# Fifteen matmuls on constant data on TensorE between the weight transposes and the first projections of a full attention

## The chip, the cores and the metric

One core of a Trainium2 chip runs the whole program. The metric is the time of one execution on the device in microseconds (us), the median of several runs; a lower time is better. A separate profiled execution gives the trace.

## What is computed

A chain of four layers on an input of shape 2 x 64 x 48 x 48 in fp32: a local attention over 7 x 7 windows, three passes of a full attention with a 3 x 3 convolution, a channel attention with a feed-forward part, and a selective-scan (Mamba) layer. The part around the change is the beginning of the second layer:

```python
def conv1x1(x, w, b):
    return jnp.einsum('nchw,oc->nohw', x, w) + b[None, :, None, None]
def _unit(x, w1, b1, a1, w2, b2, a2, w3, b3, a3, wc, bc):
    e1 = prelu(conv1x1(x, w1, b1), a1)          # queries
    e2 = prelu(conv1x1(x, w2, b2), a2)          # keys
    asm = prelu(conv1x1(x, w3, b3), a3)         # values
    q = e1.reshape(N, C, H * W).transpose(0, 2, 1)
    k = e2.reshape(N, C, H * W)
    score = jax.nn.softmax(jnp.matmul(q, k), axis=2)
    v = asm.reshape(N, C, H * W).transpose(0, 2, 1)
    att = jnp.matmul(score, v).transpose(0, 2, 1).reshape(N, C, H, W)
    return jax.nn.gelu(conv3x3(att, wc, bc), approximate=False)
res = x
for _ in range(DEPTH):                          # DEPTH = 3
    res = _unit(res, ...)
x = x + res
```

## The kernel before

The program is written by hand for each engine, with semaphores. Five stages follow one another (`stage`, L109 to L118): local attention, full attention, channel attention, feed-forward, Mamba. A stage holds one or more blocks. At the end of a block every engine drains its own work and all of them meet; after the last block of a stage the semaphores are cleared and all engines meet once more (L117, L118).

The stage `local_attention` ends with a block (from L540) in which TensorE (PE) turns 10 weight matrices (L548) and then the nine taps of the convolution's weights (L550), four PSUM banks going round; VectorE (DVE) copies each result to SBUF (L556, L560, L561). DVE makes two copies per tap, so PE is through before DVE is.

The stage `full_attention` begins with a block in which each engine sets up its own part. DVE zeroes and splits biases and weights (L911 to L932), then splits the input `stream` into a high and a low part `x_hl`, six chunks of 384 columns: L935 for the high part, L938 for the low part. PE waits for the weights and constants, and then goes through the list FIRST: six key projections, six query projections, three value projections. A key or query job is three matmuls of 384 columns (L797 to L799), a value job one of 384 columns and twelve of 64 (L786, L791). Each job then goes through ScalarE (ACT, L879), DVE (`full`, L999) and GpSimd (POOL, a cast and a subtraction: L1072 and L1074 for keys, L1079 and L1081 for queries, L1067 and L1069 for values). Jobs take turns on two PSUM banks, and `full` holds two jobs, so DVE may not write job n before POOL is through with job n-2. After the jobs come 22 products of queries with keys (L703), each reduced to its row maximum by DVE (L945), a small transposition of these maxima (L710), and then the loop over key tiles, with scores (L726, L727), the exponential on ACT, and the weighing of values (L743, L744). PSUM bank 7, which the change writes, is first used by the weighing (L744).

The stationary and moving operands that the change uses are there in both blocks: `ident` (an identity matrix) and `stream` (the result of the local attention, which nobody writes in these two blocks until much later).

Of the kernel before, what the change touches and what calls it, by code (L numbers as in the profile page):

```python
# [39 lines left out]

DEPTH = 3
A1 = H + 2
TAPS = 9
PASSES = DEPTH * B
GROUPS = PASSES * NCH
# [28 lines left out]
def program(nc, io, out):  # L74
    with ExitStack() as ctx:
        def sb(name, shape, dt=F32):
            return ctx.enter_context(nc.sbuf_tensor(name, shape, dt))
# [3 lines left out]
        for name, width in (("wq0", P), ("wk0", P), ("wv0", P), ("w1dup", P), ("w2dup", P), ("w3dup", P), ("wqk2", 2 * P),  # L81
                            ("wp2", P), ("wv2", P), ("ones64", P), ("heads", P), ("ones16", P)):
            T[name] = sb(name, [P, width])
        T["wconv"] = sb("wconv", [P, TAPS, P])
        T["win2"] = sb("win2", [P, NH, P])
        T["wout2"] = sb("wout2", [P, NH, P])
        T["wdw"] = sb("wdw", [P, NH, TAPS])
        T["win3"] = sb("win3", [P, 2 * DI])
# [10 lines left out]
        T["slopes"] = sb("slopes", [P, 3])  # L99

        stage(nc, local_attention, io, T)
        stage(nc, full_attention, T)
        stage(nc, channel_attention, T)
# [61 lines left out]
def local_attention(nc, io, T, sem):  # L165
# [5 lines left out]
    with ExitStack() as ctx:  # L171
        def sb(name, shape, dt=F32):
            return ctx.enter_context(nc.sbuf_tensor(name, shape, dt))

        PS, ident, stream = T["PS"], T["ident"], T["stream"]
        nat = {n: sb("nat_" + n, [P, P]) for n in ("wq0", "wk0", "wv0", "w1dup", "w2dup", "w3dup", "wq2", "wk2", "wp2")}
        nat["w_in"] = sb("nat_in", [P, NH, P])
        nat["w_out"] = sb("nat_out", [P, NH, P])
        nat["conv"] = sb("nat_conv", [P, C * TAPS])
        xpad = sb("xpad", [P, WP, WP])  # L180
# [32 lines left out]
        with nc.Block() as block:  # L213
            @block.sync
            def _(sp):
                sp.wait_ge(zeroed, len(zero_tiles))
                for dst, src in first:
                    sp.dma_start(dst, src).then_inc(loaded, 16)
# [19 lines left out]
            @block.vector  # L238
            def _(dve):
                for t in zero_tiles:  # L240
                    dve.memset(t[:], 0.0).then_inc(zeroed, 1)
                for t in zero_later:
                    dve.memset(t[:], 0.0)
                dve.memset(k[:].bitcast(F32), 0.0)
                dve.wait_ge(loaded, 16 * len(first))
                for t in grouped:
                    for j in range(1, 4):
                        dve.tensor_copy(t[j * GROUP:j * GROUP + CQ, :], t[0:CQ, :]).then_inc(copied, 1)
                for n, (_, dst) in enumerate(turns):
                    dve.wait_ge(turned, n + 1)  # L250
                    dve.tensor_copy(dst[:], PS[:, n, 0:P]).then_inc(evac, 1)

            @block.tensor
            def _(pe):
                pe.wait_ge(made, 1)
                pe.wait_ge(loaded, 16 * len(first))
                pe.wait_ge(copied, 3 * len(grouped))
                for n, (src, _) in enumerate(turns):
                    pe.transpose(PS[:, n, 0:P], src[:], ident[:]).then_inc(turned, 1)
# [280 lines left out]
        with nc.Block() as block:  # L540
            @block.tensor
            def _(pe):
                taps = nat["conv"][:].rearrange("o (i t) -> o t i", t=TAPS)
                for n in range(len(turns) + TAPS):
                    if n >= 4:
                        pe.wait_ge(w_copied, n - 3)
                    if n < len(turns):
                        pe.transpose(PS[:, n % 4, 0:P], turns[n][0], ident[:]).then_inc(w_turned, 1)  # L548
                    else:
                        pe.transpose(PS[0:C, n % 4, 0:P], taps[:, n - len(turns), :], ident[:]).then_inc(w_turned, 1)  # L550

            @block.vector
            def _(dve):
                for n, (_, dst) in enumerate(turns):
                    dve.wait_ge(w_turned, n + 1)
                    dve.tensor_copy(dst, PS[:, n % 4, 0:P]).then_inc(w_copied, 1)  # L556
                for t in range(TAPS):
                    n = len(turns) + t
                    dve.wait_ge(w_turned, n + 1)
                    dve.tensor_copy(T["wconv"][0:C, t, :], PS[0:C, n % 4, 0:P])  # L560
                    dve.tensor_copy(T["wconv"][C:P, t, :], PS[0:C, n % 4, 0:P]).then_inc(w_copied, 1)  # L561
# [14 lines left out]
def full_attention(nc, T, sem):  # L576

    with ExitStack() as ctx:
        def sb(name, shape, dt=F32):
            return ctx.enter_context(nc.sbuf_tensor(name, shape, dt))  # L580

        PS, ident, stream = T["PS"], T["ident"], T["stream"]
# [14 lines left out]
        att_q = sb("att_q", [P, TRIPLE, C])  # L597
        att = [sb(f"attn{b}", [P, A1, A1], F32R) for b in range(B)]
        neg = sb("neg1", [P, 2, CH])
# [87 lines left out]
        with nc.Block() as block:  # L687
            @block.tensor
            def _(pe):
                pe.wait_ge(S["bias"], 2)  # L690
                pe.wait_ge(S["wsplit"], 3)
                pe.wait_ge(S["consts"], 4)
# [613 lines left out]
def feed_forward(nc, T, sem):  # L1306
# [3 lines left out]
    with ExitStack() as ctx:  # L1310
        def sb(name, shape, dt=F32):
            return ctx.enter_context(nc.sbuf_tensor(name, shape, dt))
# [3 lines left out]
        ln = LayerNorm(nc, T, sem, sb, "ln2_", stream, xn, T["ln2w"], T["ln2b"], xc, sq)  # L1316
        hid = sb("hid", [P, NHID, A1, A1])
        diag = sb("diag", [P, NH, len(PE_TAPS), P])
# [579 lines left out]
```

## Time and profile before

| | us |
|---|---|
| median of 3 runs (lowest, highest) | 1848.39 (1838.39, 1852.66) |
| the profiled execution's own time | 1837.99 |
| its span, from the first to the last instruction | 1836.2 |
| busy: PE, DVE, ACT, POOL | 1571.7, 1297.5, 1030.7, 1006.9 |
| mean granted clock of PE | 0.895 |

Times in the trace count from the first instruction. A granted clock of 1.00 is 2.4 GHz, of 0.50 is 1.2 GHz. The busy time of PE contains modelled ends of pipelined matmuls, and at a lower clock the same matmuls are busy for longer.

### The profile page before, as it was taken

To read this page: it belongs to the slowest core of one execution; us is meant where nothing else is said; L and a number is where in the kernel's file an instruction comes from. 1 tells how busy PE (TensorE), PEld (TensorE's weight loads), DVE (VectorE), ACT (ScalarE), POOL (GpSimd) and SP (SyncE) were. 2 spreads that over 40 slices of the span, in tenths; PEclk is the share of its full clock that TensorE was granted. 3 is DMA by queue.
4 is the path that set the end of the run, shared out by engine and by line. 5 is a ranking of instruction groups with operands and counts; after the bars stand their busy time and mean duration, and the time that the engine had idled before them with its cause. 6 is when DMAs were issued, how large, how long until landed. Compare 5 with 4: busy or idle time off the path is not lost. (4 is left out here: it accounts for less than half of the span.)

```text
span 1836.2 us, 22170 instructions
## 1 busy us (share of the span) xinstructions
PE 1571.7 (86%) x7225; PEld 1213.9 (66%) x7225; DVE 1297.5 (71%) x1982; ACT 1030.7 (56%) x1578; POOL 1006.9 (55%) x784
## 2 busy tenths in 40 slices
PE   7999588998999899899989989967698647777776
PEld 4588467897888789888978988855343224454442
DVE  4488577776876677577767767733576469998996
ACT  2233246676776666676666767741353645555555
POOL 3011638766975786587568756720396006555553
PEclk9999568998999899899989999988798558999899
DMA  0010000000000000000000000000000000000000
GB/s 27 3 22 0 1 0 1 1 1 13 1 1 4 11 1 1 14 1 1 1 14 1 1 14 1 1 13 1 0 1 1 0 0 1 1 0 1 1 1 26
DMA packets 7293, 8.32 MB, mean 5 GB/s; under 512 B 5908, under 2 KB 6168, under 8 KB 6680
## 3 DMA queue, kind: packets, MB, share of 16 engines
q1 hardware_dynamic: 7048, 5.88, 1.4%
q8 instruction: 53, 0.87, 0.2%
q10 hardware_dynamic: 144, 1.18, 0.2%
q14 instruction: 48, 0.39, 0.1%
HBM read 2.33 MB, written 1.18 MB: 2 GB/s over the span
## 5 line engine op out<-in xcount | busy, mean ns | idle before, releaser
L1051 POOL TENSOR_TENSOR hsum<-hsum,hi 128x768 f32<-128x768 f32 x252 | 463.2, 1838 | 131.4 <-ACT hi L850 100.0
L960 DVE TENSOR_TENSOR lo<-PS,hi 128x768 fp32r<-128x768 f32 x324 | 308.4, 952 | 127.9 <-ACT hi L850 126.2
L945 DVE TENSOR_REDUCE kmx<-PS 128x1 f32<-128x512 f32 (+1 forms) x540 | 331.9, 632 | 38.8 <-PE PS L703 34.1
L840 ACT ACTIVATE PS<-PS 128x768 f32<-128x768 f32 x324 | 258.5, 798 | 76.4 <-PE PS L727 76.4
L850 ACT CAST hi<-PS 128x768 fp32r<-128x768 f32 x324 | 259.3, 800 | 10.0
L726 PE MATMUL PS<-q_hl,k_hh 128*128 128x384 f32 x648 | 238.5, 368 | 26.4 <-DVE lo L960 25.1
L1792 POOL TENSOR_TENSOR hc<-h,cs 128x768 f32<-128x768 f32 x96 | 175.2, 1826 | 129.3 <-DVE h L1753 121.9
L727 PE MATMUL PS<-q_hm,k_l 65*128 65x384 f32 x648 | 227.5, 351 | 0.0
L743 PE MATMUL PS<-hi,vw 128*128 128x384 f32 x648 | 226.7, 350 | 0.0
L744 PE MATMUL PS<-lo,vw 128*128 128x384 f32 x648 | 226.0, 349 | 0.0
L703 PE MATMUL PS<-k_hh,q_hl 128*128 128x512 f32 (+1 forms) x540 | 221.5, 414 | 3.9 <-DVE kmx L945 2.1
L1753 DVE TENSOR_TENSOR_SCAN h<-PS,last,dbx 128x768 f32<-128x768 f32 x96 | 174.3, 1816 | 8.2 <-ACT PS L1718 7.8
L1686 PE MATMUL PS<-hc,ident 128*128 128x384 f32 x384 | 153.6, 527 | 12.5 <-DVE yt L1758 10.8
L726 PEld LDWEIGHTS PS<-q_hl,k_hh 128*128 128x128 f32 x648 | 129.2, 199 | 45.6 <-DVE lo L960 36.0
L1718 ACT ACTIVATE PS<-dt,amat 128x768 f32<-128x768 f32 x96 | 87.0, 906 | 89.9 <-DVE h L1753 89.9
L744 PEld LDWEIGHTS PS<-lo,vw 128*128 128x128 f32 x648 | 127.8, 197 | 9.2
L727 PEld LDWEIGHTS PS<-q_hm,k_l 65*128 65x128 f32 x648 | 129.3, 200 | 3.7
L1668 PE MATMUL PS<-bc,hot_r 128*128 128x384 f32 x192 | 62.5, 409 | 78.2 <-DVE dbx L1742 58.5
L743 PEld LDWEIGHTS PS<-hi,vw 128*128 128x128 f32 x648 | 128.8, 199 | 0.2 <-DVE lo L960 0.2
L1051 POOL TENSOR_TENSOR hsum<-hi 128x768 f32<-128x768 f32 x36 | 65.4, 1816 | 109.7 <-ACT hi L850 89.7
L703 PEld LDWEIGHTS PS<-k_hh,q_hl 128*128 128x128 f32 x540 | 108.6, 201 | 24.8 <-DVE kmx L945 8.8
L1686 PEld LDWEIGHTS PS<-hc,ident 128*128 128x128 f32 x384 | 77.3, 206 | 45.1 <-issue 19.2
(321 smaller groups left out, 2872.7 us busy)
## 6 DMA issues: line engine op xcount, KB each, us to landing
y<-y SPq DMA_DIRECT2D x6, 576.0 KB, 4.5
stream<-in_x ACTq DMA_DIRECT2D x1, 1152.0 KB, 5.3
out<-res SPq DMA_DIRECT2D x3, 384.0 KB, 2.3
nat_conv<-in_L_conv_wc SPq DMA_DIRECT2D x2, 144.0 KB
nat_in<-in_L_conv_w_in SPq DMA_DIRECT2D x2, 64.0 KB
nat_out<-in_L_conv_w_out SPq DMA_DIRECT2D x2, 64.0 KB
win<-in_L_conv_W_in SPq DMA_DIRECT2D x2, 64.0 KB
brow<-in_L_conv_b SPq DMA_DIRECT2D x6, 0.2 KB
```

The costliest lines, as they stand in the source:

```text
L703: pe.matmul(PS[:, bank(("key", g, j)), 0:at.stop - at.start], q_hl[b][:, q], k_hh[b][:, at], start=True, stop=True).then_inc(S["kmm"], 1)
L726: pe.matmul(o, k_hh[b][:, t], q_hl[b][:, chunk(c)], start=True, stop=False)
L727: mm = pe.matmul(o, k_l1[b][:, t], q_hm[:, g % 2, :], start=False, stop=True)
L743: pe.matmul(PS[:, BANK_O, 0:CH], vt[b][:, at:at + P], hi[:, n % NHI, h, :], start=first, stop=last)
L744: mm = pe.matmul(PS[:, BANK_O + 1, 0:CH], vt[b][:, at + C:at + C + P], lo[:, n % NLO, h, :], start=first, stop=last)
L840: act.activation(ps, ps, ACT.Exp).then_inc(S["pos"], 1)
L850: act.copy(hi[:, n % NHI, :, :], PS[:, BANK_S[n % 2]:BANK_S[n % 2] + 2, 0:CH]).then_inc(S["hi"], 1)
L945: dve.tensor_reduce(kmx[:, g % 2, t, w:w + 1], PS[:, bank(("key", g, j)), 0:min(512, N - 512 * w)], AX.X, ALU.max).then_inc(S["kred"], 1)
L960: dve.tensor_tensor(lo[:, n % NLO, :, :], PS[:, BANK_S[n % 2]:BANK_S[n % 2] + 2, 0:CH], hi[:, n % NHI, :, :].bitcast(F32), ALU.subtract).t ...
L1051: pool.tensor_tensor(hsum[:, g % 2], before, hi[:, n % NHI].bitcast(F32), ALU.add).then_inc(S["acc"], 1)
L1686: mm = pe.matmul(PS[:, BANK_Y + j, 0:CH], ident[:], hc[:, s % NB, j * CH:(j + 1) * CH], start=(s == 0), stop=(s == DS - 1))
L1792: pool.tensor_tensor(hc[:, s % NB, :], h[:, s % NB, :], cs[:, s % NB, :], ALU.mult).then_inc(s_hc, 1)
```

## The change

A constant gives two numbers, 3 and 12. Three matmuls follow the transposes at the end of PE's last block in the local attention. Twelve stand at the head of PE's program in the full attention, ahead of its first waits. Each multiplies the identity with the first 512 columns of `stream`, in fp32, into PSUM bank 7. They wait for no semaphore and raise none, and nobody reads what they write.

```diff
@@ -40,6 +40,7 @@
 DEPTH = 3
 A1 = H + 2
+FILL = (3, 12)
 TAPS = 9
@@ -548,6 +549,8 @@
                         pe.transpose(PS[:, n % 4, 0:P], turns[n][0], ident[:]).then_inc(w_turned, 1)
                     else:
                         pe.transpose(PS[0:C, n % 4, 0:P], taps[:, n - len(turns), :], ident[:]).then_inc(w_turned, 1)
+                for _ in range(FILL[0]):
+                    pe.matmul(PS[:, 7, :], ident[:], stream[:, 0:512], start=True, stop=True)
@@ -687,6 +690,8 @@
             @block.tensor
             def _(pe):
+                for _ in range(FILL[1]):
+                    pe.matmul(PS[:, 7, :], ident[:], stream[:, 0:512], start=True, stop=True)
                 pe.wait_ge(S["bias"], 2)
                 pe.wait_ge(S["wsplit"], 3)
                 pe.wait_ge(S["consts"], 4)
```

## Rows read from the trace of the kernel before

**Rows 1.** The page: span, and PE's granted clock in 40 slices

```profile
span 1836.2 us, 22170 instructions
...
PEclk9999568998999899899989999988798558999899
```

**Rows 2.** Stretches around the change: length, busy time of each engine, PE's clock

```profile
core 0: us, PE busy (x) PEld busy (x) DVE busy (x) ACT busy (x) POOL busy (x), PEclk, DMA share, GB/s
182.00:184.00 2.00, 2.00 (x10) 1.36 (x10) 1.99 (x11) 0.00 (x0) 0.00 (x0) 0.68 0.01 4
184.00:190.00 6.00, 2.38 (x7) 0.67 (x5) 4.76 (x17) 0.00 (x0) 0.00 (x0) 0.50 0.00 0
190.00:202.00 12.00, 0.00 (x0) 0.00 (x0) 10.00 (x27) 4.22 (x2) 6.93 (x4) 0.50 0.01 1
202.00:221.00 19.00, 15.30 (x37) 10.25 (x37) 9.30 (x17) 5.82 (x12) 14.35 (x20) 0.50 0.00 0
221.00:230.00 9.00, 9.00 (x40) 8.81 (x40) 1.84 (x3) 1.29 (x4) 6.65 (x9) 0.50 0.01 2
230.00:248.00 18.00, 14.81 (x27) 6.63 (x27) 13.99 (x24) 0.77 (x2) 1.44 (x2) 0.50 0.00 0
248.00:256.00 8.00, 6.87 (x22) 5.70 (x20) 3.35 (x5) 4.48 (x7) 1.82 (x1) 0.50 0.00 0
```

**Rows 3.** Timeline, end of the transposes: start, length, engine, line

```profile
186.73 0.42 PE L550 MATMUL PS<-ident,nat_conv 128*64 128x128 f32 x1 [0.19 <-DVE wconv L561]
...
188.84 0.28 DVE L561 COPY wconv<-PS 64x128 f32<-64x128 f32 x1
```

**Rows 4.** Line 540, end of block: drains of PE and DVE, ns, start

```profile
L540 PEldq DRAIN  x1: 478/478/478, 186.7 to 186.7; - x1
L540 DVEq DRAIN  x1: 1540/1540/1540, 187.6 to 187.6; - x1
```

**Rows 5.** Timeline of PE in the scan: fp32 matmuls by the identity

```profile
1773.93 2.90 PE L1686 MATMUL PS<-hc,ident 128*128 128x384 f32 x4 [2.17 <-DVE yt L1758]
...
1777.39 1.45 PE L1686 MATMUL PS<-hc,ident 128*128 128x384 f32 x4
```

**Rows 6.** Line 1686: ns of one record, shortest, median, longest

```profile
L1686 PE MATMUL PS<-hc,ident x384: 483/486/980, 1521.2 to 1812.5; 128*128 128x384 f32 x192
```

**Rows 7.** Stretches of the scan around rows 5, columns as in rows 2

```profile
1774.00:1776.00 2.00, 2.00 (x4) 1.09 (x5) 2.00 (x2) 0.00 (x0) 0.77 (x1) 0.50 0.04 8
1776.00:1778.00 2.00, 2.00 (x8) 1.46 (x7) 2.00 (x2) 0.77 (x1) 0.00 (x0) 0.81 0.00 0
```

**Rows 8.** Timeline, setup of the full attention and its first projection

```profile
190.56 4.92 POOL L1032 MEMSET attn<- 128x2500 f32 x2 [19.24 <-POOLq L118]
...
202.37 0.66 PE L797 MATMUL PS<-ones_r,bias_r 128*128 128x384 f32 x1 [15.21 <-DVE x_hl L938]
...
203.55 1.01 DVE L938 TENSOR_TENSOR x_hl<-stream,x_hl 64x384 fp32r<-64x384 f32 x2
...
204.60 1.21 DVE L999 SCALAR_TENSOR_TENSOR full<-neg,oms,PS 128x384 f32<-128x384 f32 x2
```

**Rows 9.** Timeline: POOL's first and last key or query step, DVE's last job

```profile
205.28 0.50 POOL L1072 CAST k_hh<-full 128x384 fp32r<-128x384 f32 x1 [7.70 <-DVE full L999]
...
224.07 1.00 POOL L1081 TENSOR_TENSOR q_hl<-full,q_hl 64x384 fp32r<-64x384 f32 x1
...
230.29 0.61 DVE L999 SCALAR_TENSOR_TENSOR full<-neg,oms,PS 128x384 f32<-128x384 f32 x1 [2.27 <-ACT neg L879]
```

**Rows 10.** The stretch of the 22 maxima, DVE's line 945 alone

```profile
230.80:247.60 16.80, 13.29 (x22) 0.50 0.00 0
```

**Rows 11.** Two stretches before the clock fell, and after, as in rows 2

```profile
357.00:360.00 3.00, 3.00 (x28) 3.00 (x27) 1.23 (x2) 1.78 (x3) 2.92 (x3) 1.00 0.00 0
360.00:362.00 2.00, 2.00 (x10) 1.77 (x10) 1.73 (x4) 0.00 (x0) 1.91 (x2) 0.55 0.00 0
1414.00:1418.00 4.00, 2.17 (x6) 0.96 (x6) 1.79 (x3) 2.25 (x4) 1.96 (x5) 1.00 0.00 0
1418.00:1420.00 2.00, 2.00 (x5) 1.10 (x4) 2.00 (x1) 0.54 (x2) 2.00 (x1) 0.59 0.04 8
```

## The prediction

> **What bounds the kernel now.** I read the page first. Over a span of 1836.2 us PE's granted clock is near full in most slices and drops to five tenths in the fifth [rows 1]. A slice is 45.9 us, so the fifth runs from 184 to 230, which is where the change sits. Then the stretches around it [rows 2]: the clock falls within 182 to 184, during the transposes, and stays at 0.50 through the setup of the second stage, in which PE does nothing for 12 us, through the first projections, the values, the 22 query-key products and the first score steps, to beyond 256. So some 75 us run at 1.2 GHz, and in most of them PE has work. A reader may take all of that for the prize. It has to be asked stretch by stretch what sets the pace there, and whether a clock that is lifted before 202 would still be up when it is wanted.
>
> - Around 187 to 191 DVE sets the end of the block: PE's last transpose starts at 186.73, DVE's last copy ends at 189.12 [rows 3]. Both engines drain before they meet, and a drain lasts until the engine's own work is done (PE's 478 ns from 186.7, DVE's 1540 ns from 187.6, so to 189.14) [rows 4]. The next stage begins at 190.56 [rows 8].
> - From there DVE sets the pace: PE's first projection waited 15.21 us, at last for `x_hl`, and started at 202.37. DVE then still had splits of `x_hl` to do, until 204.56, and took up the first job's `full` only behind them, at 204.60 [rows 8].
> - The twelve key and query jobs are paced by POOL: from 205.28 to 225.07 is 19.79 us, 1.65 us per job [rows 9]. PE's clock doesn't enter.
> - The value jobs are PE's: from 221 to 230 it is busy for the whole 9.00 us at clock 0.50 [rows 2].
> - The 22 maxima are DVE's in the main: 13.29 of 16.80 us [rows 10]. The first score steps are PE's again.
>
> **The change part by part.** Nothing is removed and nothing waits on a semaphore. What it adds is 15 matmuls, and the two groups stand in very different places.
>
> *Price of one.* The nearest rows are fp32 matmuls by the same identity with 384 columns: two records each, of 980 ns at the low clock and 486 ns at the full one [rows 6]. Four records last 2.90 us and 1.45 us [rows 5], so one follows the next after (2.90 - 0.98) / 3 = 0.64 us and (1.45 - 0.49) / 3 = 0.32 us; the rest of a record (0.34 and 0.17 us) is its tail. With 512 columns that is 0.85 and 0.43 us per record, 1.71 and 0.85 us per matmul.
>
> *Three at the end of the block.* They start at about 187.0, behind the last transpose [rows 3]. All at 1.2 GHz they end at 187.0 + 6 x 0.85 + 0.34 = 192.4, all at 2.4 GHz at 187.0 + 6 x 0.43 + 0.17 = 189.8. The cover for them is DVE's drain, and it ends at 189.14 [rows 4]. So the meeting of the engines, and with it everything behind, is 0.6 to 3.3 us later. Here the added work is on the path: POOL, ACT and DVE are held as well, since all wait for PE. The clock is 0.50 when the three start [rows 2]. In the scan the same kind of matmul, issued back to back from 1773.93 on, still ran at 0.50 for the next two microseconds, and the rise came between 1776 and 1778 [rows 5, 7]. A rise between the third and the fifth microsecond would shorten the last of the three. I take 3.0 us, near the slow end, because clock and precedent both speak for it.
>
> *Twelve at the head of the next block.* PE had 202.37 - 190.56 = 11.8 us of idle time there, and it moves by the same 3.0 us. The twelve are 24 records: 24 x 0.43 = 10.2 us at full clock, 20.5 us at 1.2 GHz. With 4 us at the low clock first, as in the scan, they take 4.0 + (24 - 4.7) x 0.43 = 12.3 us. Then PE is free 0.5 us after `x_hl` comes. That is covered too, as DVE can't take the first job's `full` before its own splits are done, 2.2 us after the projection's start [rows 8]. I cost them at nothing; without that cover, 0.5 us.
>
> *What a full clock gives back.* In the key and query jobs nothing, since POOL paces them. There, PE is busy for 15.30 of 19.00 us at 0.50 [rows 2]; at twice the clock this is some 40% of the time, in short bursts between waits for DVE and POOL. The question is whether the clock stays up in that. The trace has two stretches to compare: it fell behind 1414 to 1418, where PE was busy for 2.17 of 4.00 us at full clock, and behind 357 to 360, where PE was busy throughout, with narrow matmuls [rows 11]. The value jobs are narrow as well (12 of 13 matmuls have 64 columns). So I take it that the clock is up at the first projection and is lost again while POOL sets the pace, and that the values, the maxima and the first score steps then run at 0.50, as they do now. Give-back: zero, at most a little at the first job.
>
> The Trainium skill (TensorE: Matmul & The Clock Gate, section "Why this matters for your kernels") puts it down to idle gaps of PE between bursts of matmuls that the clock drops. By that rule filling the 12 us gap would be enough, as the gaps between the projections are short, and the sum would be the second case below. The trace goes against it as the only cause: between 357 and 360 PE had no gap, and the clock fell [rows 11].
>
> *Sum.* 3.0 + 0 - 0 = +3.0 us. The profiled execution took 1837.99 us, 1.8 more than its span; it would take 1841.0. That execution lies at the lower end of the three runs (1838.39 to 1852.66), whose median is 1848.39. The cost doesn't depend on where in that spread a run falls, so the forecast is 1848.4 + 3.0 = 1851.4 us.
>
> **The rivals.**
>
> 1. *The clock holds from the first projection on.* For it: PE's gaps in that stretch are about a microsecond. Against it: rows 11. Its worth: the last `full` of the values can't come before POOL is through with the first value job, some 1.5 us behind 225.07, so at 226.6 and not 230.29: -3.7 us [rows 9]. The maxima lose at most DVE's idle time, 16.80 - 13.29 = 3.5 us; I take -2.9, as some of it is hand-over [rows 10]. Of the 6.87 us that PE is busy between 248 and 256 [rows 2] at most half goes: -2.7. Together -9.3, with the 3.0 us of the block's end -6.3: 1842.1 us.
> 2. *The twelve don't lift the clock, and PE becomes late.* This is the side of a slowdown. All 24 records at 1.2 GHz end 20.5 us after 193.6, at 214.1, where `x_hl` is ready at 205.4. The first projection is 8.7 us late, of which 0.4 us hide behind DVE's splits, so the time is 1848.4 + 3.0 + 8.3 = 1859.7 us. It decides from the point where more than about half of the twelve run at 1.2 GHz. For it: between 202 and 256 PE was busy in most of the time, and the clock didn't rise [rows 2]. Against it: the scan's fp32 matmuls, issued back to back, did lift it [rows 7].
> 3. *The change does next to nothing.* The three run at full clock soon, the twelve hide, the clock is lost: +0.6 to +1.5 us, 1849.0 to 1849.9 us. For it: nothing but the lower price. Against it: 0.50 at their start.
>
> **How the numbers follow.** I give the forecast 0.68, the first rival 0.14, the second 0.07, the third 0.11. The forecast with the spread of the runs shown (10 us below the median to 4 above) covers 1841 to 1856. The first rival and the third lie in it. For low runs of the first I go down to 1840 and for late ends of the twelve up to 1857, and leave the second out: 1840 to 1857 us. A change of 1%, about what a measurement of this kernel can tell from none, is 18.5 us, more than any case here gives: the best is -6, the worst +11. So 0.94 for within 1%, 0.03 on each side for what the runs scatter.
>
> **What the profile would show.** Right: the engines meet at about 192 and POOL's first memset is at about 193.5, 3 us later; the three show records near 1 us; the clock is at 1.00 when the first projection starts, at about 205.4, and back at 0.50 before the values begin; the key and query jobs still take 1.65 us each; the products and maxima look as before. Wrong: a clock of 1.00 through 210 to 260, with 22 maxima in 14 us (first rival); a first projection beyond 207, waiting on nothing but PE (second); a meeting of the engines at 190 (third). The forecast would also fail if the later rises and falls of the clock, which the page shows in every part of the span, came to lie otherwise after a shift of 3 us; nothing in this trace prices that but the spread of the runs.

## The result, and the profile after

| | before | after |
|---|---|---|
| median of the runs of one comparison, us | 1844.28 (11 runs; 1831.94 to 1853.40, and a stray one of 2775.9) | 1856.74 (11 runs, 1847.79 to 1864.61) |
| ratio, with its 95% interval | | 1.0063 [1.0036, 1.0091] |
| the profiled execution's own time, and span | 1837.99, 1836.2 | 1849.01, 1847.3 |

On 1848.4 us the ratio is 11.6 us (6.6 to 16.8). The forecast was 1851.4, with 1840 to 1857 as its range. The measured 1856.74 lies in it by 0.3 us and is within 1%; set on the median that the forecast started from, the 11.6 us give 1860.0, beyond it. The upper bound was made of the spread of the runs and of late ends of the twelve, and what happened was neither, so that the time falls inside is luck in part. The sign of the 3 us was right and their size was not. The same kernel timed a second time, beside other runs of the kernel before, gave 1.0034 [1.0005, 1.0063], or 6.3 us.

The page of the changed kernel, span and granted clock in 40 slices:

```profile
span 1847.3 us, 22230 instructions
...
PEclk9999669998989899999989999988798558999989
```

The fifth slice went from five tenths to six [rows 1]; that is all that the page shows of the clock that was to be lifted. The stretches, columns as in [rows 2]:

```profile
184.00:190.00 6.00, 5.23 (x11) 2.03 (x10) 4.82 (x17) 0.00 (x0) 0.00 (x0) 0.52 0.00 0
190.00:192.00 2.00, 1.10 (x3) 0.19 (x1) 0.00 (x0) 0.00 (x0) 0.00 (x0) 1.00 0.00 0
192.00:203.00 11.00, 10.44 (x24) 4.48 (x24) 9.55 (x17) 4.23 (x2) 7.03 (x4) 1.00 0.00 1
203.00:207.00 4.00, 0.09 (x1) 0.00 (x0) 3.52 (x9) 0.00 (x0) 0.00 (x0) 0.97 0.00 0
207.00:226.00 19.00, 15.08 (x36) 10.12 (x36) 9.41 (x18) 5.40 (x11) 13.91 (x19) 0.50 0.01 1
226.00:235.00 9.00, 8.67 (x40) 8.58 (x39) 2.21 (x4) 1.47 (x3) 6.97 (x10) 0.50 0.00 0
235.00:253.00 18.00, 14.80 (x27) 6.65 (x27) 13.88 (x24) 1.00 (x2) 1.57 (x3) 0.50 0.00 0
253.00:261.00 8.00, 6.87 (x22) 5.47 (x21) 3.21 (x6) 3.96 (x6) 1.52 (x1) 0.50 0.00 0
```

The clock rises in the last quarter microsecond before 190 (0.52 over 6 us), so in the second of the three matmuls, stays at 1.00 through the twelve, and is at 0.50 again from 207 on. In the stretch 203 to 207 PE has next to nothing to do (0.09 us), and 0.97 over 4 us puts the fall at about 206.8. From 207 to 261 the rows are nearly those of before [rows 2], 5 us later. Where these 5 us come from, the timeline shows. PE first (start, length), with the drains at the end of the block (ns, start) behind it:

```profile
187.02 4.08 PE L553 MATMUL PS<-stream,ident 128*128 128x512 f32 x6
192.56 10.54 PE L694 MATMUL PS<-stream,ident 128*128 128x512 f32 x24 [1.46 <-PEq L119]
...
207.89 0.66 PE L802 MATMUL PS<-ones_r,bias_r 128*128 128x384 f32 x1 [4.79 <-DVE x_hl L943]
```

```profile
L541 PEldq DRAIN  x1: 4315/4315/4315, 186.8 to 186.8; - x1
L541 DVEq DRAIN  x1: 1540/1540/1540, 187.7 to 187.7; - x1
```

PE's drain is now the one that ends last, 4315 ns against DVE's 1540 [rows 4]. The twelve are done at 203.1, but the first projection starts at 207.89, after 4.79 us in which PE waited for `x_hl`; before, it started at 202.37 [rows 8]. So it is 5.52 us late, and PE's work explains only the first part of it. POOL and DVE in the setup, in the timeline:

```profile
192.52 4.30 POOL L1037 MEMSET attn<- 128x2500 f32 x2 [21.13 <-POOLq L119]
196.76 1.19 POOL L1038 CAST conv_w<-wconv 128x576 fp32r<-128x576 f32 x1
...
193.31 3.53 DVE L921 TENSOR_SCALAR oms<-slopes 128x3 f32<-128x3 f32 x1
193.79 3.24 DVE L923 CAST bias_r<-brow 1x384 fp32r<-1x384 f32 x1
...
198.40 1.38 DVE L931 TENSOR_TENSOR w1lo<-w1dup,w1hi 128x128 fp32r<-128x128 f32 x1
...
199.90 0.28 DVE L931 TENSOR_TENSOR w3lo<-w3dup,w3hi 128x128 fp32r<-128x128 f32 x1
```

The stage starts at 192.52 instead of 190.56 [rows 8]: +1.96 us, which is the three matmuls. The other 3.56 us are in the setup, from POOL's start to the first projection: 15.37 us instead of 11.81. A tiny operation, `oms` with three columns, lasts 3.53 us, and all of DVE's setup moves with it. The next section takes this up. Then the jobs and the maxima, POOL's first and last step and DVE's last `full` in the timeline:

```profile
210.79 0.50 POOL L1077 CAST k_hh<-full 128x384 fp32r<-128x384 f32 x1 [11.17 <-DVE full L1004]
...
229.61 1.00 POOL L1086 TENSOR_TENSOR q_hl<-full,q_hl 64x384 fp32r<-64x384 f32 x1
...
235.84 0.61 DVE L1004 SCALAR_TENSOR_TENSOR full<-neg,oms,PS 128x384 f32<-128x384 f32 x1 [2.27 <-ACT neg L884]
```

DVE's line of the maxima alone, in their stretch, columns as in [rows 10]:

```profile
236.30:253.20 16.90, 13.30 (x22) 0.50 0.00 0
```

From 210.79 to 230.61 is 19.82 us for twelve jobs, as before (19.79 [rows 9]). The last `full` is 5.55 us late, and the 22 maxima take what they took [rows 10]. So 5.5 of the 11.0 us between the two profiled executions are there by the end of the products, and the rest arises later, where the program is the same. One profile of each kernel can't say more of that rest; the section on the later clock takes it up.

### The profile page after: what moved, and what is told of

It is laid out like the page before. It is cut to its first block and busy times, and to the rows that moved or that the text cites. A ratio compares the mean times of both kernels' runs of the same rounds, so it can differ in the third digit from the quotient of the medians.

```text
span 1847.3 us, 22230 instructions
## 1 busy us (share of the span) xinstructions
PE 1589.8 (86%) x7255; PEld 1225.3 (66%) x7255; DVE 1300.9 (70%) x1982; ACT 1029.7 (56%) x1578; POOL 1006.7 (54%) x784
```

## The experiments

Three accounts were set against each other. **Lateness**: the three matmuls and the longer setup make everything behind later, and that is the loss. **Load**: PE's matmuls at full clock slow DVE or POOL down in the setup. **The later clock**: the loss, or a part of it, comes from where the clock's later falls happen to lie, and not from the first 65 us at all. All kernels compute the whole output.

### Each group alone

```diff
-FILL = (3, 12)
+FILL = (3, 0)      # first kernel
+FILL = (0, 12)     # second kernel
```

> Only the three matmuls at the block's end, none at the head of the next block. All theories: the next stage starts about 2 us later than the 190.56 of before (POOL's first memset near 192.5), as in the changed kernel. Theory of order (DVE and POOL exclude one another in some instructions of the setup, and which of them gets in first at about 2 us after the start is a matter of nanoseconds, not of PE): the stretch from POOL's first memset to the first projection is 11.8 or 15.4 us, either may come. Theory of load (the twelve matmuls running beside the setup slow DVE and POOL): it is 11.8 us, as there are no matmuls beside it, and the first projection comes at 204.4. Time: +2 to +3 us by the theory of load (ratio about 1.0015), +2 to +6 by the theory of order.

> Only the twelve matmuls at the head of the block. The stage starts at 190.56 as before. They start at the low clock and end at about 190.6 + 12 to 14 = 203 to 205. Theory of load: the setup takes 15.4 us with matmuls beside it, the first projection comes at 206, +3.5 us and the ratio is about 1.002 to 1.004. Theory of order: 11.8 or 15.4 us; with 11.8 the projection comes at 202.4 to 205, behind the matmuls. If most of the loss of the changed kernel came from the twelve, the ratio is 1.004 to 1.006, if from the three, 1.000 to 1.002.

The three alone: 0.9975 [0.9936, 1.0014]; the stage starts 1.96 us later and the first projection comes 11.8 us behind it, as before. The twelve alone: 1.0048 [1.0014, 1.0082], with nothing at the block's end. PE's timeline with the twelve alone:

```profile
188.51 13.34 PE L694 MATMUL PS<-stream,ident 128*128 128x512 f32 x24 [3.44 <-PEq L119]
201.28 0.73 PE L802 MATMUL PS<-ones_r,bias_r 128*128 128x384 f32 x1
```

Two of its stretches, columns as in [rows 2]:

```profile
194.00:201.00 7.00, 7.00 (x17) 3.12 (x17) 6.34 (x16) 0.00 (x0) 1.41 (x2) 0.99 0.00 0
...
208.00:212.00 4.00, 3.30 (x9) 2.14 (x8) 1.23 (x2) 0.98 (x2) 3.65 (x6) 0.50 0.00 0
```

Without the three ahead, the twelve begin at the low clock and take 13.34 us; PE itself is then the last to be ready for the first projection, by about 1 us, of which 0.4 us hide behind DVE's splits. DVE's setup kept its old length. The two ratios don't add up to that of the change, and neither follows its lateness (1.9 us and 0.6 us): the one with the larger delay came out lower. Lateness alone doesn't make these ratios.

### The setup: a meeting of DVE and POOL

The kernel before once more, the changed kernel twice more, a shorter fill, and the changed kernel with POOL's memsets held back until DVE has split the weights:

```diff
-FILL = (3, 12)
+FILL = (0, 0)      # as before
+FILL = (3, 2)      # PE is done before DVE and POOL meet
```

```diff
 # FILL = (3, 12) kept
+                pool.wait_ge(S["wsplit"], 3)
                 for b in range(B):
                     pool.memset(att[b]...)
```

> The kernel before, with no matmul added, profiled once more. Theory of order: the setup from POOL's first memset to the first projection is 11.8 or 15.4 us, a 15.4 here would settle for it. Theory of load: 11.8 us. The clock falls near 183 and rises near 258 to 265 in any case.

> The changed kernel itself, profiled once more. If DVE and POOL meet in the setup in the same order whenever the matmuls run at full clock beside them, the stretch from POOL's first memset to the first projection is 15.4 us again; if the order is chance, 11.8 or 15.4. The stage starts near 192.5 in any case, and the clock has fallen again before or within 4 us after the first projection.

> The whole change, with POOL's two memsets (and the convolution weights behind them) held until DVE has split the weights, so that the two engines don't meet there. Theory of order: the oms, bias and weight steps of DVE lose nothing to POOL, the setup from the engines' meeting to the first projection takes at most 11.8 us instead of 15.4, and the first projection comes at about 203.5 to 204.3; the loss against the kernel before shrinks by about 3.5 us, to +2 to +8 us. Theory of load: DVE's steps stay slow beside the matmuls, the first projection stays near 207.9 and the loss stays near +12 us.

> Three matmuls at the block's end and two, not twelve, at the head, so that PE is through about 1.8 us after the stage's start, before DVE and POOL compete some 2.1 us after it. If a matmul at full clock running in that moment is what lets POOL's second memset in ahead of DVE, the stretch from POOL's first memset to the end of DVE's weight split is 4.1 us, as in all kernels without matmuls there. If the lifted clock or the three at the end do it by themselves, it is 7.7 us as in both profiles of the changed kernel.

> The changed kernel timed again, to tell 5.5 us (the lateness of the first projection, ratio 1.003) from 11.6 us (what the first timing gave, ratio 1.0063, 1.0036 to 1.0091). Theory of delay alone: 1.002 to 1.004. Theory of something beyond it: 1.005 to 1.008.

| kernel | PE between POOL's start and the meeting | `oms`, us | POOL's start to first projection, us |
|---|---|---|---|
| as before, once more | idle | 1.41 | 11.81 |
| changed | twelve, full clock | 3.53 | 15.37 |
| changed, second profile | twelve, full clock | 3.53 | 15.37 |
| changed, third profile | twelve, full clock | 1.42 | 11.81 |
| the three and two more | done just before | 1.41 | 11.81 |
| the twelve alone | twelve, low clock | 1.41 | 12.81 (PE is late) |
| changed, POOL waits | twelve, full clock | 0.16 | POOL's start moved; first projection at 204.66, 12.0 behind the stage's start |

The timeline of POOL and DVE in the kernel that is as before (POOL's second memset stands alone here):

```profile
190.88 2.80 POOL L1037 MEMSET attn<- 128x2500 f32 x1
...
189.55 1.41 DVE L921 TENSOR_SCALAR oms<-slopes 128x3 f32<-128x3 f32 x1
190.03 1.12 DVE L923 CAST bias_r<-brow 1x384 fp32r<-1x384 f32 x1
```

The timeline of the third profile of the changed kernel, which shows the short setup although PE is at full clock throughout:

```profile
192.13 4.92 POOL L1037 MEMSET attn<- 128x2500 f32 x2 [20.85 <-POOLq L119]
...
192.93 1.42 DVE L921 TENSOR_SCALAR oms<-slopes 128x3 f32<-128x3 f32 x1
...
192.17 10.54 PE L694 MATMUL PS<-stream,ident 128*128 128x512 f32 x24 [1.46 <-PEq L119]
203.94 0.41 PE L802 MATMUL PS<-ones_r,bias_r 128*128 128x384 f32 x1 [1.23 <-DVE x_hl L943]
```

A stretch of the same profile, columns as in [rows 2]; 0.51 over 6 us puts the fall at about 206.1:

```profile
206.00:212.00 6.00, 4.75 (x12) 3.42 (x12) 2.66 (x6) 1.48 (x3) 4.71 (x7) 0.51 0.01 1
```

The timeline of the changed kernel with POOL held back:

```profile
193.45 0.16 DVE L921 TENSOR_SCALAR oms<-slopes 128x3 f32<-128x3 f32 x1
...
195.98 4.30 POOL L1038 MEMSET attn<- 128x2500 f32 x2 [24.48 <-DVE w3lo L931]
```

Read the two operations side by side. `oms` needs 0.16 us when POOL is silent. Where POOL is at its first memset, `oms` lasts until that one ends: 189.55 + 1.41 = 190.96 in the kernel as before, and POOL's second memset, at 190.88, then takes 2.80 us instead of half of 4.30, so it is POOL that waits there. In the changed kernel `oms` lasts from 193.31 to 196.84, and POOL's two memsets from 192.52 to 196.82. DVE waited for both: POOL's second went first, although `oms` had been there since 193.31. Then the two memsets take 4.30 us together, and 4.92 us where DVE gets in between. With DVE's order lost, POOL's cast (1.19 us) and DVE's `w1lo` (1.38 against 0.29 us) get in each other's way too, which makes 3.56 us in all. Since holding POOL back takes this wait away while PE does the same, it is shown to be a wait between DVE and POOL. It also makes a new one: POOL's subtraction, moved to 200.98, then runs beside the six casts of `x_hl`, which take 2.66 us instead of 1.62 (the longest 1.32 instead of 0.34), and so the first projection came at 204.66, where 203.5 to 204.3 was expected. The Trainium skill (SBUF — State Buffer, section "SBUF: two separate sides") says that DVE and GpSimd share one pair of ports as an exclusive lock, held for a whole instruction, when the DVE instruction runs in a two-port mode or reads two SBUF inputs (this only against a GpSimd instruction that reads SBUF), while PE waits for nobody at its own ports. The trace agrees: `oms` took 3.53 us instead of 0.16, DVE's memset of `bias_r` took 0.38 us with and without POOL's memset beside it, and PE's twelve took 10.54 us in each case. Which mode `oms` runs in, no run here shows.

Which of the two goes first isn't set by the program alone. `oms` starts 0.79 or 0.80 us behind POOL in all the profiles of the first four rows of the table, and the outcome differs. The load account, that matmuls at full clock slow the others, falls with the third profile of the changed kernel and with the unchanged times of DVE's other operations. The long setup came in two of the three profiles of the changed kernel, and in none of the ten of other kernels in which DVE meets POOL, but in none of those ten did PE run matmuls at full clock at that moment. Whether fast matmuls next to them tip the order, or chance did, stays open. Without this meeting the ratio is 1.0039 [1.0005, 1.0073], against 1.0063 and 1.0034 with it; the intervals overlap, so these ratios don't give its price.

### Only the delay

No matmul at all; instead DVE zeroes spare memory ahead of `k_l`, for some 6 us, 2.4 us or 0.6 us:

```diff
-FILL = (3, 12)
+FILL = (0, 0)
+spare = hi[0:1].rearrange("p n h c -> p (n h c)").bitcast(F32)
+dve.memset(spare[:, 0:2304], 0.0)        # 6 us: and spare[:, 2304:3840], hsum, neg;
+                                         # 2.4 us: this alone; 0.6 us: spare[:, 0:576]
```

> No matmul added; DVE's setup is drawn out by about 5.5 us with memsets of spare memory, so that the first projection comes at about 207.9, as in the changed kernel. Theory of delay (what the changed kernel loses is the lateness of the first projection, nothing else): the time is as in the changed kernel within the runs' scatter, +5.5 us at least; if a later start also shifts the work against the moments at which the clock changes, as much as +11 us (ratio 1.003 to 1.006). Theory of the matmuls (they cost something beyond the lateness, by the clock or by the load): the ratio is 1.003, half of the changed kernel's loss.

> No matmul added; DVE's setup is drawn out by about 2 us, so that the first projection comes at about 204.4, as with the three matmuls alone (whose ratio was 0.9975, 0.9936 to 1.0014). Theory of delay: +2 us in the stretch up to the first exponential, and behind it the same scatter as in the kernel before, ratio near 1.001. If a shift against the moments at which the clock changes decides the rest, the time is like that with the three matmuls, at or below the kernel before (0.996 to 1.000).

> No matmul; DVE's setup is drawn out by about half a microsecond, which is how late the first projection comes with the twelve alone (whose ratio was 1.0048, 1.0014 to 1.0082). Theory of the matmuls: without them half a microsecond costs half a microsecond, ratio 1.000. Theory of the shift (a later start, however small, changes which of the later steps run at the low clock): the ratio may be as with the twelve, 1.002 to 1.006.

Measured, from the longest delay to the shortest: 1.0045 [1.0014, 1.0076], 1.0019 [0.9981, 1.0057] and 0.9984 [0.9947, 1.0020]. The stretches of the longest delay:

```profile
190.00:208.00 18.00, 0.00 (x0) 0.00 (x0) 14.73 (x31) 4.22 (x2) 6.93 (x4) 0.50 0.00 1
208.00:227.00 19.00, 15.18 (x36) 10.13 (x36) 9.46 (x17) 5.52 (x12) 14.11 (x19) 0.50 0.00 0
227.00:257.00 30.00, 26.07 (x72) 17.25 (x73) 15.95 (x28) 2.83 (x6) 8.35 (x11) 0.50 0.00 1
```

PE does nothing for 18 us, the first projection comes 6 us late, the clock is at 0.50 throughout, and the time is that of the changed kernel: a late first projection is enough for a loss of this size, and no matmul is needed for it (how much of it is the delay itself, the next part says). The row from 208 to 227 is nearly that from 207 to 226 of the changed kernel, so what the twelve left behind in the clock was worth nothing there.

### The later clock

The profiled execution of the kernel before and that of the same program with `FILL = (0, 0)` differ far behind the place of the change. The stretch from 300 to 600 us of the first, and then of the second, columns as in [rows 2]:

```profile
300.00:600.00 300.00, 281.94 (x1564) 252.24 (x1565) 218.24 (x347) 205.84 (x286) 212.78 (x158) 0.95 0.02 5
```

```profile
300.00:600.00 300.00, 287.64 (x1524) 259.60 (x1525) 212.53 (x337) 194.17 (x271) 208.12 (x156) 0.90 0.01 3
```

The same program, a clock of 0.95 or 0.90 over the same 300 us, and 1564 or 1524 matmuls done in it. Each run lists its mean granted clock, so this can be followed over all of them. The 83 runs of the kernel before that stand beside the experiments took 1829 to 1865 us at clocks of 0.899 to 0.881; a straight line through them is time = 3559 - 1924 x clock, and the runs lie 2.3 us about it (correlation -0.96); the three sets of runs that they come from lie 0.7 us or less from it on average. Nearly all of the scatter goes with the clock. With that line each kernel's mean time can be split: how far its clock differs (1.9 us per 0.001), and what is left at equal clock. What the filling itself adds to the mean clock is taken off first, from its own profile: 17.1 us at 1.00 instead of 0.50 are 0.0046 for the changed kernel.

| kernel | later by, us, in its profile | mean clock, filling taken off (before: 0.8895) | of the time by that, us | left at equal clock, us | lateness's own low clock put back, us |
|---|---|---|---|---|---|
| changed, 11 runs | 5.5 | 0.8876 | +3.6 | +3.4 ± 2.0 | +5.6 |
| changed, second timing, 12 runs | 1.6 | 0.8874 | +4.0 | +4.3 ± 1.1 | +4.9 |
| 6 us delay, no matmul | 6.0 | 0.8868 | +5.1 | +3.7 ± 1.4 | +6.1 |
| 2.4 us delay | 2.4 | 0.8887 | +1.5 | +2.9 ± 1.3 | +3.9 |
| 0.6 us delay | 0.6 | 0.8919 | -4.7 | +2.6 ± 1.7 | +2.8 |
| the three alone | 1.9 | 0.8930 | -6.8 | +2.6 ± 1.5 | +3.4 |
| the twelve alone | 0.6 | 0.8880 | +2.8 | +2.0 ± 1.6 | +2.2 |
| changed, POOL waits | 2.1 | 0.8878 | +3.2 | +2.0 ± 1.2 | +2.9 |

("Later by" is from the last transpose to the first exponential, against before; the error is twice that of the mean.) The columns so far count part of the lateness as clock: 6.0 us more at 0.50, in a run whose mean is 0.89, lower that mean by 6.0 x 0.39 / 1848 = 0.0013, which is 2.4 us on the line. The last column, an estimate like the others and with the same errors, puts this back. By it the changed kernel and the longest delay cost what they are late, 5.6 us for 5.5 and 6.1 for 6.0, with or without matmuls. The others cost 2.2 to 4.9 us for 0.6 to 2.4, so up to some 2 us more than they are late, and the second timing 3.3 more; its other runs left no trace, and in them the setup may have gone the long way. So at equal clock the loss is the lateness, to within a few us. What remains of the clock's share for the changed kernel, 1.4 and 3.4 us, is a mean clock that is lower by 0.001 to 0.002. (That makes 7.0 and 8.3 us against the mean of the 83 runs, 1847.8; the runs of before in the first comparison had a mean of 1844.7, which adds another 3 there.) The three sets of runs of the kernel before have mean clocks of 0.8910, 0.8889 and 0.8884, so the same program shows differences of that size too. This is why the three alone, which cost 3.4 us at equal clock, came out 0.25% lower. Whether a later start shifts the clock's later path down or the draws fell so can't be told from these sets: the two kernels that are latest have a low clock, but so have the twelve alone, which are 0.6 us late.

### Matmuls between the jobs

The first rival said what a clock that holds is worth. To see it, small matmuls of constants go between the jobs too, where PE waits for POOL (`hold`: 384 columns, fp32r, into bank 7), so that PE isn't left half idle there. Ten stand ahead of them, and none at the block's end. The second version puts more of them after the value jobs and three after the maxima.

```diff
-FILL = (3, 12)
+FILL = (0, 10)
+HOLD = {'k': 3, 'q': 3, 'v': 2, 'key': 1}   # second version: 'v': 5, and hold(3) behind max_row(0)
+def hold(n):
+    for _ in range(n):
+        pe.matmul(PS[:, 7, 0:CH], w_hi[0][:], ones_r[:], start=True, stop=True)
 # behind each job of FIRST:  hold(HOLD[j[0]])
 # behind each of the first 22 products:  hold(HOLD["key"])
```

> The first rival of the prediction, made true: ten matmuls at the head (none at the end of the block before), and behind each key or query job three, behind each value job two, behind each of the 22 products one more small matmul on constants, so that the clock is lifted and stays up. If the clock at 0.50 is what makes the stretch from the first projection to the first score steps slow, the clock is at 1.00 from about 195 to 260, the 22 maxima end at about 240 to 241 instead of 247.6, and the kernel is faster by about 9 us (ratio 0.995). If POOL and DVE set the pace in more of it than was reckoned, the gain is 0 to 4 us. If the small matmuls come in the way of the jobs, it is slower.

> The kernel that held the clock, mended where it fell: five instead of two small matmuls behind each value job, and three more behind the transposition of the maxima. Theory (the low clock is what the values, products and first score steps cost): the clock stays at 1.00 from about 195 beyond 256, the 22 maxima end 6 to 8 us earlier after the last transpose than in the kernel before (60.4 us behind it), the first exponential 7 to 8 us earlier (before: 63.5), ratio about 0.995 to 0.997. Rival (PE's added work or the other engines take it back): the first exponential is no more than 4 us earlier, as in the first try, and the ratio is 0.998 to 1.001.

The first version: 0.9990 [0.9949, 1.0031]. Its stretches:

```profile
202.00:221.00 19.00, 15.65 (x80) 12.45 (x79) 7.99 (x14) 5.53 (x12) 16.05 (x22) 1.00 0.01 1
221.00:230.00 9.00, 9.00 (x39) 8.11 (x38) 3.71 (x6) 1.88 (x4) 6.48 (x9) 0.56 0.00 0
230.00:248.00 18.00, 14.98 (x58) 9.11 (x57) 13.16 (x24) 3.56 (x5) 0.09 (x1) 0.94 0.00 0
```

The clock held through the key and query jobs, fell about 1.1 us into the second row (0.56 over 9 us), among the narrow matmuls of the value jobs, where PE was busy without a gap, and came back in the maxima. The first exponential, 244.67, is 59.8 us behind the last transpose instead of 64.0: 4.2 us earlier, where about 9 us of gain were expected, and the ratio doesn't tell that from none. The second version: 0.9932 [0.9892, 0.9973], median 1837.9 against 1849.88. Its stretches:

```profile
196.00:202.00 6.00, 6.00 (x15) 2.40 (x13) 5.34 (x13) 0.00 (x0) 1.50 (x2) 1.00 0.00 0
202.00:221.00 19.00, 15.37 (x73) 12.11 (x72) 9.23 (x17) 5.91 (x12) 14.35 (x20) 1.00 0.00 1
221.00:230.00 9.00, 8.93 (x60) 8.08 (x60) 3.73 (x6) 1.99 (x4) 7.95 (x11) 1.00 0.00 0
230.00:243.00 13.00, 11.89 (x46) 6.38 (x45) 11.82 (x22) 0.00 (x0) 0.27 (x1) 1.00 0.01 1
```

Its timeline, with DVE's last `full` and ACT's first and ninth exponential, and behind it the same two exponentials of the kernel before:

```profile
228.07 0.62 DVE L1012 SCALAR_TENSOR_TENSOR full<-neg,oms,PS 128x384 f32<-128x384 f32 x1 [1.79 <-ACT neg L892]
...
244.61 0.80 ACT L853 ACTIVATE PS<-PS 128x768 f32<-128x768 f32 x1 [1.06 <-PE PS L733]
...
259.98 0.80 ACT L853 ACTIVATE PS<-PS 128x768 f32<-128x768 f32 x1 [0.28 <-PE PS L733]
```

```profile
250.70 0.80 ACT L840 ACTIVATE PS<-PS 128x768 f32<-128x768 f32 x1 [1.74 <-PE PS L727]
...
267.52 0.80 ACT L840 ACTIVATE PS<-PS 128x768 f32<-128x768 f32 x1 [0.28 <-PE PS L727]
```

Now the clock is at 1.00 from 196 to 295. POOL's last query job ends at 225.23, against 225.07 [rows 9]: no gain in the jobs that POOL paces. The last `full` is at 228.07 (230.29 [rows 9]), the maxima end at 242.76 (247.56), the first exponential is at 244.61 (250.70), and the ninth at 259.98 (267.52): 7.5 us ahead, with the transposes ended at the same moment. On 1848.4 us the ratio is a gain of 12.6 us (5.0 to 20.0), so the 7.5 us lie in its interval. So matmuls of constants do pay here, where they stand in the gaps between the jobs, and this version is faster than both kernels.

## Why the prediction was right and wrong

**The block's end, +3.0 (bounds 0.6 to 3.3): mis-sized, +1.96.** The mechanism was as written: PE's drain took over from DVE's, and POOL, ACT and DVE were held with it. The clock rose at 189.8, in the second of the three, so all of the third ran at 1.00. The value lay inside the bounds and I chose the slow end. Rows 7 held a better price: 0.81 over 1776 to 1778 puts the rise in the scan at 1776.8, which was taken as about 4 us behind 1773.93 and is 2.8. A rise that comes like that one is at 189.8, and by the forecast's own prices per record the three then end at 191.1, +2.0. (In the third profile it came at 189.0, so the place varies.)

**The twelve at the head cost nothing: this is the step that failed.** The forecast looked for the danger in PE (is it free when `x_hl` comes?), and there it was right: PE was free at 203.1 and waited. But "nothing waits on a semaphore" was read as "nothing else moves". The setup that covers the twelve is DVE's, and it can itself become longer: in two of three profiles DVE lost its turn to POOL's memset, +3.56 us. The trace of before held the sign of it, a setup in which an operation of three columns takes 1.41 us while POOL zeroes, and I priced neither order. In the third profile the twelve did cost nothing, so the term's size depends on the order: 0 or 3.56 us.

**The clock is up at the first projection, and lost while POOL paces.** In the profile of the changed kernel it was gone at 206.8, a microsecond before the projection at 207.89, after PE had been idle for 3.7 us; in the third profile it was up at the first projection (203.94) and fell 2.2 us later, as forecast. In both it was at 0.50 from 207 on.

**Give-back zero.** As forecast: 1.65 us per key or query job, values, maxima and first scores at 0.50 and at their old lengths. The delay without matmuls, which took as long, shows the same.

**That the spread of the runs adds nothing.** I wrote that the cost doesn't depend on where in the spread a run falls and set it on the median. At equal clock, with the lateness put back whole, the cost is 5.6 and 4.9 us: near the lateness with the longer setup in it (5.5 in two of three profiles), and not the +3.0. The measurements came to +11.6 and +6.3, and what they show beyond that goes with the mean clock of the runs compared. In its last sentence the forecast named this as a thing that only the spread of the runs prices. The runs do: 1.9 us per 0.001 of mean clock. Why the changed kernel's clock, its filling and its lateness apart, was lower by 0.001 to 0.002 in both timings is open.

**The first rival's worth, -9.3.** The last two kernels show that it was a real prize, and nearly as large: -2.1 for the values, counted to the first maximum, 228.74 instead of 230.82 (forecast -3.7), -2.7 for the maxima (-2.9), then -1.3 up to the first exponential and -1.5 to the ninth, where the forecast had -2.7 together. What the rival lacked was a way to keep the clock. The forecast calls this rival "the second case" in one place; the sum meant there is this one's, 1842.1. The Trainium skill (TensorE: Matmul & The Clock Gate, section "Why this matters for your kernels") advises to leave no long idle gaps of PE between bursts of matmuls, so that the throughput doesn't drop. The second version agrees, with 1.00 from 196 to 295; in the first the clock fell in the value jobs with PE busy, and in [rows 11] it fell behind 3.00 of 3.00 busy us, so idle gaps aren't the only cause.

**The second rival**, PE late because the twelve run at the low clock, appeared in part when the twelve stood alone: 13.34 us, PE late by 1 us. The three ahead of them are what kept it away.

## What to carry to other kernels

Matmuls of constants that lift the clock before a stage are worth something only if the stage keeps it: ask what paces the first microseconds behind them, and where another engine does, put some of them between the jobs as well. A cover is a sum of operations that can itself move: where DVE's small setup operations meet long memsets of GpSimd, price both orders, or let one wait. And before a third of a per cent is explained, set the runs against their mean granted clock: here runs that lie 35 us apart follow a line, 2.3 us about it. A change's own stretch at the low clock has to be taken off that mean first, or a part of what it costs is put down to the clock.

## What the hardware showed that was not expected

- An operation of 128x3 elements took 0.16, 1.41 or 3.53 us, by whether POOL's memsets of 128x2500 were absent, let DVE in between, or went both first; with the same start to within 0.01 us the order came out either way.
- The clock fell about 1.1 us into a stretch in which PE was busy for 9.00 of 9.00 us, with the value jobs and two small matmuls behind each; with five behind each, PE was busy for 8.93 us in the same stretch and the clock stayed at 1.00.
- The clock that the change had lifted, 1.00 from 189.8 on, was gone at 206.8, before the first matmul that it was meant for; where the setup was short, it was gone 2.2 us behind that matmul.
- One program's executions differ by 35 us, and the time goes with the mean granted clock (correlation -0.96).
